# Layer norm with four tokens to a partition, three of four blocks normalised by ScalarE, and the first product u on VectorE

## The edit

- A partition holds four consecutive tokens of a group (4 KB in one run of x) instead of token p of four blocks of 128. The buffer of normalised rows gets the row pitch of `xn_rows` (258 values), its two extra columns are set to zero once, and whole rows are stored. TensorE's transposes write with a stride of four, which puts the tokens back in order.
- Of the four blocks of a group VectorE normalises one and ScalarE three.
- The buffers of normalised rows reach further into h, so the zeroing of h's upper half moves from the start of GpSimd's program to behind the last group. The store of the gates waits for the last rows.
- The first u moves from GpSimd to VectorE, behind the token numbers.

```diff
 def groups(a):
-    return a.rearrange("(i j p) d -> i p j d", p=P, j=G)
+    return a.rearrange("(i p j) d -> i p j d", p=P, j=G)

-xn = h[:, 0:GPP].rearrange("p a t -> p (a t)").rearrange("p (a j d) -> p a j d", a=U, d=D)
+xn = h[:].rearrange("p a t -> p (a t)")[:, 0:U * G * (D + 2)].rearrange("p (a j d) -> p a j d", a=U, d=D + 2)

-GV = G // 2
+GV = G // 4

 # SyncE
-x_g, xn_g = groups(xf), groups(xn_d[:, 0:D])
+x_g, xn_g = groups(xf), groups(xn_d)

 # TensorE, turn_group
-mm = turn(bank[:, 2 * (pos % 2) + k, j * P:(j + 1) * P], xn[:, pos % U, j, k * P:(k + 1) * P], True)
+mm = turn(bank[:, 2 * (pos % 2) + k, :].rearrange("p (t j) -> p j t", j=G)[:, j, :],
+          xn[:, pos % U, j, k * P:(k + 1) * P], True)

 # ScalarE
-act.sem_inc(xn_act, XNA0)
...
 for j in range(GV, G):
-    ins = act.activation(xn[:, r, j, :], xt_in[:, r, j, :], ACT.Identity, ...)
+    ins = act.activation(xn[:, r, j, 0:D], xt_in[:, r, j, :], ACT.Identity, ...)
...
+for r in range(U):
+    act.wait_ge(xn_out[r], 16 * (NGRP // U) + 1)
 act.dma_start(xn_d[:, D:D + 2].rearrange("(i p) d -> p i d", p=P), gates[:]).then_inc(gates_out, 16)

 # GpSimd
+for r in range(U):
+    ins = pool.memset(xn[:, r, :, D:D + 2], 0.0)
+ins.then_inc(xn_act, XNA0)
...
-pool.memset(h[:, GPP:2 * GPP, :], 0.0).then_inc(zeroed, 1)
... # b2 is split here
+for r in range(U):
+    pool.wait_ge(xn_out[r], 16 * (NGRP // U) + 1)
+pool.wait_ge(turned, NGRP + TURNED0)
+pool.memset(h[:, GPP:2 * GPP, :], 0.0).then_inc(zeroed, 1)
 pool.dma_start(b2_d.rearrange("r (p c) -> p r c", p=P), b2_cut[:]).then_inc(b2_out, 16)
...
-pool.wait_ge(oh_used, 2 * NT // OHB + 2)
-pool.wait_ge(b_in[0], 16)
-for g in (0, 1):
-    pool.wait_ge(dtx_in[g], 16)
-make_u(0, 0)

 # VectorE
 for j in range(GV):
-    ins = dve.tensor_scalar(xn[:, r, j, :], xt_in[:, r, j, :], ...)
+    ins = dve.tensor_scalar(xn[:, r, j, 0:D], xt_in[:, r, j, :], ...)
...
 dve.tensor_scalar(tok, tok, T - 1, None, ALU.bitwise_and).then_inc(map_ready, 1)
+dve.wait_ge(b_in[0], 16)
+for g in (0, 1):
+    dve.wait_ge(dtx_in[g], 16)
+dve.tensor_tensor(u[:, 0:2, :], dtx[:, 0:2, :], b_sb[:, 0, :].unsqueeze(1).to_broadcast([P, 2, S]),
+                  ALU.mult).then_inc(u_ready, 1)
```

More of the change, by code:

```diff
@@ L815, in normalise @@
                 for j in range(GV, G):
-                    ins = act.activation(xn[:, r, j, :], xt_in[:, r, j, :], ACT.Identity,
+                    ins = act.activation(xn[:, r, j, 0:D], xt_in[:, r, j, :], ACT.Identity,
                                          scale=rstd[:, s2, j:j + 1], bias=shift[:, s2, j:j + 1])
@@ L1285, in _ @@
                     for j in range(GV):
-                        ins = dve.tensor_scalar(xn[:, r, j, :], xt_in[:, r, j, :], mv[:, s2, j, 0:1],
+                        ins = dve.tensor_scalar(xn[:, r, j, 0:D], xt_in[:, r, j, :], mv[:, s2, j, 0:1],
                                                 rstd[:, s2, j:j + 1], ALU.subtract, ALU.mult)
```

## The program it belongs to

```python
xn = _layernorm(x)                                  # no scale, no shift
# state-space branch: 32 states for each of 256 channels
dt = softplus(xn @ dt_w.T + dt_b); b = xn @ B_w.T + B_b; c = xn @ C_w.T + C_b
A  = -exp(log_A)
h  = exp(A * dt) * h + (dt * xn)[..., None] * b     # scan over the tokens of a sequence
y  = (h * c).sum(states) + D_skip * xn
# mixture of 8 experts, the best 2 of each token, capacity 4096, 256 -> 1024 -> 256
out = x + y + moe(xn)
```

## Where the time went without the edit

| | before |
|---|---|
| time, median of 3 | 3672.07 us |
| profiled execution, its time / its span | 3666.01 us / 3664.3 us |
| busy share: PE, DVE, ACT, POOL | 83%, 98%, 72%, 89% |
| granted TensorE clock, mean | 0.985 |
| DMA queue q1 | 536.81 MB, 45.3% of 16 engines |
| loads of x | 33 of 512 KB, median 5.7 us to landing |
| loads of b | 258 of 512 KB, median 4.2 us to landing |

### Profiler output for the unedited kernel

One profiled execution on the slowest core, in us unless ns is written; L12 is line 12 of the kernel. 1 busy time (PEld: TensorE's weight loads), 2 busy tenths in 40 slices (PEclk: granted clock), 3 DMA queues, 4 the chain that ended last, 5 costly groups with the idle time before them and its releaser, 6 DMA issues.

```text
span 3664.3 us, 61784 instructions
## 1 busy us (share of the span) xinstructions
PE 3047.8 (83%) x16364; PEld 2037.0 (56%) x16364; DVE 3581.4 (98%) x2138; ACT 2644.1 (72%) x5125; POOL 3253.3 (89%) x1332
## 2 busy tenths in 40 slices
PE   5678888888888888888888888888888888888886
PEld 3455555555555555555555555555555555555554
DVE  7889999999999999999999999999999999999998
ACT  5557777777777777777777777777777777777776
POOL 1039999999999999999999999999999999999997
PEclk8789999999999999999999999999999999999999
DMA  8974565655556565665566555655656555565656
GB/s 258 255 183 132 156 173 175 186 162 164 154 159 170 163 170 162 186 174 141 151 186 176 162 169 168 186 137 156 173 175 186 163 163 156 158 169 164 171 164 177
DMA packets 336733, 626.10 MB, mean 171 GB/s; under 512 B 50230, under 2 KB 221389, under 8 KB 336144
## 3 DMA queue, kind: packets, MB, share of 16 engines
q1 hardware_dynamic: 265728, 536.81, 45.3%
q0 software_dynamic: 54272, 85.27, 13.4%
q10 hardware_dynamic: 16400, 0.13, 0.7%
HBM read 513.60 MB, written 125.78 MB: 174 GB/s over the span
## 4 chain that ended last, share of the span: by engine, by line
PE 34%; issue 24%; ACT 18%; DVE 17%; DMA 3%; ACTq 2%; POOL 1%; DVEq 0%; SPq 0%; POOLq 0%
PE bank L702 14%; PE bank L711 12%; DVE hc L1398 8%; DVE h L1410 7%; ACT bank L907 6%; ACT ht L952 5%; PE bank L663 3%; PE bank L539 2%; ACT gate L996 2%; ACT zv L846 1%; ACT bcv L851 1%; ACT gate L1002 1%; DMA dt<-x 1%; DMA bc_rows<-bcv 1%; PE bank L674 1%
## 5 line engine op out<-in xcount | busy, mean ns | idle before, releaser
L1147 POOL TENSOR_TENSOR u<-dtx,b_sb 128x2048 f32<-128x2048 f32 x513 | 2416.6, 4711 | 37.7 <-DMA dtx<-dtx_rows 14.7
L1410 DVE TENSOR_TENSOR_SCAN h<-bank,u 128x1024 f32<-128x1024 f32 x1024 | 2287.9, 2274 | 9.2 <-POOL u L1147 6.5
L907 ACT ACTIVATE bank<-dt,a_neg 128x1024 f32<-128x1024 f32 x1026 | 1127.5, 1106 | 193.7 <-DVE h L1410 165.4
L702 PE MATMUL bank<-xgt,w_sb 128*128 128x256 f32 x4096 | 1011.6, 390 | 232.8 <-ACT ht L952 216.4
L1398 DVE TENSOR_TENSOR hc<-h,bank 128x2048 f32<-128x2048 f32 x514 | 1163.1, 2263 | 8.6 <-ACT bank L991 6.5
L702 PEld LDWEIGHTS bank<-xgt,w_sb 128*128 128x128 f32 x4096 | 738.5, 190 | 575.2 <-issue 495.0
L711 PE MATMUL bank<-w_sb,ht 128*128 128x256 f32 x4096 | 934.8, 381 | 0.0
L711 PEld LDWEIGHTS bank<-w_sb,ht 128*128 128x128 f32 x4096 | 760.6, 190 | 113.8 <-issue 15.7
L952 ACT ACTIVATE ht<-bank,b_sb 128x256 f32<-128x256 f32 x1024 | 422.8, 463 | 321.1 <-PE bank L702 294.5
L663 PE MATMUL bank<-hc,rsum 128*32 128x512 f32 x4112 | 547.6, 605 | 1.3 <-DVE hc L1398 1.3
L1134 POOL DMA_INDIRECT out_rows<-o_sb,sidx x258 | 415.1, 1609 | 47.0 <-issue 37.9
(11 more groups left out here) (133 smaller groups left out, 1981.7 us busy)
## 6 DMA issues: line engine op xcount, KB each, us to landing
b_sb<-bc_rows SPq DMA_DIRECT2D x258, 512.0 KB, 4.2
c_sb<-bc_rows SPq DMA_DIRECT2D x258, 512.0 KB
dtx<-dtx_rows SPq DMA_DIRECT2D x132, 512.0 KB
dt<-dt_rows SPq DMA_DIRECT2D x132, 512.0 KB, 5.4
w_sb<-w SPq DMA_DIRECT2D x18, 1024.0 KB, 5.4
dt_rows<-dt_n SPq DMA_DIRECT2D x137, 128.0 KB, 3.8
dtx_rows<-dtx_n SPq DMA_DIRECT2D x137, 128.0 KB
dt<-x SPq DMA_DIRECT2D x33, 512.0 KB, 5.7
```

The lines of the kernel that those rows point to most:

```text
L702: mm = pe.matmul(m_ps[:, c, :], w1_sb[:, kk, ch * P:(ch + 1) * P], xgt[:, kk, :], start=(kk == 0), stop=(kk == KD - 1))
L907: act.activation(a_ps[k % 2], dt[:, k % GPP, :], ACT.Exp, scale=a_neg[:, col:col + 1]).then_inc(a_ready, 1)
L1147: pool.tensor_tensor(u[:, gp:gp + 2, :], dtx[:, gp:gp + 2, :], b_sb[:, jb, :].unsqueeze(1).to_broadcast([P, 2, S]), ALU.mult).then_inc(u_r ...
L1410: dve.tensor_tensor_scan(h[:, k, :], a_ps[k % 2], u[:, k % UB, :], 0.0, ALU.mult, ALU.add).then_inc(scan_done, 1)
```

## A guess before measuring

The prediction saw no single engine saturated for long in the layer norm, with a ring of four buffers filling the remainder, and VectorE busy for 98% of the span. It summed 6 + 1.5 - 1 = 6.5 us to 3665.5 us, range 3659 to 3672 us.

## Measured

New time over old: 0.9965, so close to no change.

| | before | after |
|---|---|---|
| time, median | 3671.82 us (6 runs, 3668.85 to 3675.4) | 3659.26 us (6 runs, 3658.23 to 3659.65) |
| profiled execution, time / span | 3666.01 / 3664.3 us | 3659.36 / 3657.6 us |
| busy share: PE, DVE, ACT, POOL | 83, 98, 72, 89% | 83, 98, 73, 89% |

The ratio is 0.9965 with a 95% interval of 0.9954 to 0.9976: the change makes the kernel faster by 12.6 us by the medians, between 8.8 and 16.9. The pair of profiled executions shows 6.7 us of this; the execution of before that was profiled was faster than any of these six timed runs, so the traces are read for where stalls are, and the sizes are taken over several kernels further down.

A forecast was written before the change was run, and what follows sets the result against it.

The forecast's parts named there:

- The rest of the loop is unchanged: Loop behind the layer norm and first u: the change was to alter nothing more there, so no term was added.
- The period should fall from 3.6 to about 3.4 us: Layer norm: 4 KB runs cut VectorE's load wait and one normalise block leaves VectorE; 32 groups save about 6 us.
- I take 1.5 us: First u off GpSimd: VectorE's cast falls from 3.78 to about 0.4 us, u costs it 2.3; 1 to 3 gained.
- I charge 1 us: GpSimd's 3.5 us memset of half of h, moved behind the last group, may delay VectorE's routing or dtx's first product.
- The other side: Layer norm: ScalarE lengthens the ring by 0.5 us a group, loads gain nothing, memset costs 3.5 us; slower had 0.05.
- The worst case of 3683 us: Whole kernel: the time forecast if ScalarE lengthens the layer norm's ring without load gains and the memset costs 3.5 us.
- the likeliest case: Whole kernel: a time within 0.2% of before, given chance 0.53, against 0.42 for faster by over 0.2%.

## Afterwards

### Why the prediction was wrong: a stall in the loop that it put at nothing, and a gain in the layer norm that came otherwise

The kernel became faster by 12.6 us (8.8 to 16.9), where 6.5 us were forecast. Two effects of like size made the gain. The layer norm ends 5.8 us earlier, mainly because of the runs of 4 KB; and the third block gives ScalarE's program 32 more instructions ahead of the loop, which takes a stall of 5.8 us out of the second step of the loop. The second was not forecast at all.

- **"The rest of the loop is unchanged": the step that failed.** Before the change ScalarE stood still for 3.12 us in the second step, between one activation and the next, with no wait that the profile shows and a packet of an instruction queue in that stretch. TensorE ran empty, came back at a granted clock of 0.50, and VectorE lost 5.8 us: the step took 32.19 us, after the change 26.42 us. That the added instructions do it and not the third block's work was shown by activations of one element, put at the start of ScalarE's program and good for nothing else: on the kernel before, 35 of them took the second step from 32.19 to 26.43 us and the time from 3671.61 to 3662.31 us. All three profiled kernels with two blocks on ScalarE and no such activations have the stall, all five others have not. So the stall depends on how many instructions stand ahead of the loop. That it is a wait for code is inferred from the queue's name and the one packet in each stall. The Trainium skill, "Runtime: NRT & Kernel Launch", section "Instruction fetch mechanics", says that an engine's instructions are fetched in blocks of 16 KiB, the next while it executes the current one, that crossing a block's end is mostly hidden, and that a taken branch to a place outside the window forces a fetch before the engine goes on. If the stall is such a fetch, the trace disagrees in part: the packets of q14 are of 8 KB, the second step is straight code inside a loop body of 16 steps with no branch before the stall, and the wait is not hidden.
- **"The period should fall from 3.6 to about 3.4 us: 32 groups save about 6 us": the size came out, the mechanism did not.** The mark is VectorE's first operation behind the routing counts. It starts at 149.0 us on average over the three kernels with runs of 1 KB and two blocks on each engine (147.02 to 150.66), and at 143.2 us over the two with 4 KB and one to three: 5.8 us less. Of this 4.9 us were there by the ninth group; over the next 24 groups a group took 3.60 in place of 3.71 us, which gives 2.6 us and not the 0.2 us a group of the forecast; and 1.7 us were lost again behind the last group. The forecast counted the block taken from VectorE as a gain. With 4 KB, two and two on each engine ended the layer norm at 140.7 us on average, 2.5 us before one to three. VectorE waits longer for the loads by what it saved, 18.8 for 10.9 us in 80 us, and ScalarE's third block stands ahead of each store. With the runs of 1 KB put back alone, the layer norm of the changed kernel ended at 151.19 us, about 8 us later than the 143.2, and the kernel lost half of its gain (0.9982 for 0.9965).
- **The first u, "I take 1.5 us": the mechanism was right, the size is not resolved.** The cast that ran beside GpSimd's product took 3.78 us, and 0.29 us without it; VectorE pays 2.28 us. From the first operation on the slot map to the first scan the kernel before needs 7.9 us and the changed one 6.7, and the first step is 1 us shorter, since GpSimd's second u comes earlier: 2.1 us together in these stretches. In the times it does not stand clear of the noise: moving u alone measured 0.9994 (0.9985 to 1.0003), and putting it back alone on the changed kernel 0.9961 (0.9948 to 0.9975) against 0.9965. That the two engines exclude each other is what the Trainium skill, "SBUF — State Buffer", section "SBUF: two separate sides", states for some of their operations: a port pair that VectorE and GpSimd share is an exclusive lock, held for the whole instruction. The cast agrees: it ended 0.15 us after GpSimd's product. It is not so for every operation: VectorE's sum just ahead of the cast, half of it read from a bank of PSUM, took 0.42 us beside the same product and 0.42 us without it.
- **The memset, "I charge 1 us": it cost nothing where it went, and had cost 3.3 us where it was.** At its new place it fell into 5.3 us in which VectorE was waiting for the logits. At its old place, from 12.48 to 15.98 us, it held up two small operations of VectorE, which took 3.82 us in place of 0.53, and the statistics of the second group started at 17.27 us in place of 12.79. This is a part of the 4.9 us by the ninth group. How much of it reaches the end is not separated: every kernel with the memset at the start also has runs of 1 KB. Moved, with runs of 1 KB and one block to three, it left the kernel 1.4 us ahead at the ninth group and no earlier at the end of the layer norm (151.19 against 149.0 us).
- **The other side, ScalarE's third block as 0.5 us a group with no gain from the loads:** the mechanism was real, at 2.5 us with runs of 4 KB and not the 16 us of 32 groups; what it costs with runs of 1 KB was not tried. The worst case of 3683 us does not add up either: 16 us and 3.5 us for the memset would be 3691.6 us.

The sum of the marks is 5.8 us of layer norm, 5.8 us of stall and 2.1 us of u, 13.7 us against 12.6 us (8.8 to 16.9). The account is not closed by that. In the profiled pair these stretches differ by 10.3 us and the spans only by 6.7, because the loop from its fourth to its last step took 3268.3 us after and 3264.8 us before. Over the eight kernels, whose code there is the same, it took 3264.8 to 3269.3 us; why is open. The range, 3659 to 3672 us, just held the time (3659.26), by luck, since it had no term for the stall; the likeliest case, a change within 0.2%, did not come.

The kernel can keep what it gained and drop what it lost: with runs of 4 KB, two blocks on each engine and 32 idle activations at the start it took 3651.94 us, 0.9943 (0.993 to 0.9955) of before.

### What to carry to other kernels

Before a loop is called unchanged, look in its first steps for idle time marked "issue" with a packet of an instruction queue inside it: such a stall can come or go with the number of instructions ahead of the loop, and a part undone for an experiment can move it too, so each experiment's trace has to be read for it. Neither sign is enough alone: VectorE has 3.3 to 4.9 us of "issue" near 180 us in all eight traces with no instruction packet in it, and two packets in the changed kernel's first step went with 0.16 us of it. A few idle instructions ahead of the loop are the test. Moving work off an engine that waits for loads mostly lengthens its wait, as it did here. When work moves away from GpSimd or within its program, look at what VectorE did beside it, at the old place as well as at the new one. And when two parts of a change work against each other in the time (here 2.5 us lost, 5.7 us gained by the same line), only stage marks in the trace tell them apart.

### What the runs showed of the hardware that was not expected

- A stall of 3.1 to 4.1 us on ScalarE cost 5.7 to 6.8 us in the second step of the loop (33.20, 32.19 and 32.14 us for 26.4). In the kernel before, TensorE, after 4.2 us without work, was granted half its clock, and eight matmuls took 3.75 us instead of 1.97. Why only the first pass through the loop body has the stall, and how far apart the places are at which code is loaded, was not tried.
- A memset of 128 x 4096 values on GpSimd (3.50 us) held up small operations of VectorE that ran beside it: two of them took 3.82 us in place of 0.53.
- With reads and writes of 512 KB in turn, runs of 1 KB moved 282 to 286 GB/s at a DMA share of 0.93 to 0.95, and runs of 4 KB 300 to 307 GB/s at 0.84 to 0.85 (20 to 120 us, four kernels each).
- The layer norm with runs of 1 KB and two blocks on each engine varied from one kernel's profile to the next by 3.6 us although its code was the same (147.02 to 150.66 us), so the pair of profiles alone would have put the gain of the layer norm at 3.25 us.
